# Five-tile chunks at two graphs' ends and after routed experts, and slot lists built on TensorE

**Profiler page.** One profiled execution on the slowest core, in us unless ns is written; L12 is line 12 of the kernel. 1 busy time (PEld: TensorE's weight loads), 2 busy tenths in 40 slices (PEclk: granted clock), 3 DMA queues, 4 the chain that ended last, 5 costly groups with the idle time before them and its releaser, 6 DMA issues. The chain is left out here.

```text
span 6574.1 us, 74488 instructions
## 1 busy us (share of the span) xinstructions
PE 4153.8 (63%) x19721; PEld 3180.9 (48%) x19721; DVE 3486.5 (53%) x9357; ACT 1778.9 (27%) x5559; POOL 3137.6 (48%) x2996
## 2 busy tenths in 40 slices
PE   3534664196388844439955788842499535888765
PEld 3323442175267634437743455522388413665554
DVE  7435667111588744652236888845011136888833
ACT  2013554021111011111104777721123102322211
POOL 0327773476477724756713555401677304555400
PEclk9986777598566665559976878765799767999877
DMA  2115441165355500111114656610466434555400
GB/s 79 52 38 132 127 129 50 38 202 159 92 145 144 139 11 13 20 13 36 25 53 143 187 172 184 172 49 21 116 203 203 122 74 127 150 142 143 106 11 25
DMA packets 445765, 665.14 MB, mean 101 GB/s; under 512 B 177436, under 2 KB 323458, under 8 KB 443069
## 3 DMA queue, kind: packets, MB, share of 16 engines
q0 software_dynamic: 154096, 354.45, 21.9%
q1 hardware_dynamic: 270464, 287.84, 14.4%
q10 hardware_dynamic: 20800, 18.09, 1.0%
HBM read 598.34 MB, written 61.67 MB: 100 GB/s over the span
## 5 line engine op out<-in xcount | busy, mean ns | idle before, releaser
L1939 POOL DMA_INDIRECT L2g_edges_other<-L2g_table,L2g_edges_picks x416 | 396.4, 953 | 553.3 <-PE L2g_edges_sum_ps L2104 232.7
L1939 POOL DMA_INDIRECT L3g_edges_other<-L3g_table,L3g_edges_picks x416 | 427.9, 1029 | 438.8 <-PE L3g_edges_sum_ps L2104 176.7
L1617 POOL DMA_INDIRECT L1g_edges_other<-L1g_rows,L1g_edges_picks x416 | 434.5, 1045 | 197.0 <-issue 108.5
L1939 POOL DMA_INDIRECT L0g_edges_other<-L0g_other,L0g_edges_picks x416 | 428.2, 1029 | 156.1 <-issue 114.3
L2039 ACT ACTIVATE L2g_edges_other<-L2g_edges_other 128x64 f32<-128x64 f32 x1664 | 402.3, 333 | 0.1
L1683 PE MATMUL L1g_edges_sum_ps<-L1g_edges_other,L1g_edges_hot 128*125 128x257 f32 x832 | 340.6, 571 | 86.0 <-DMA L1g_edges_other<-L1g_rows,L1g_edges_picks 72.6
L984 POOL DMA_INDIRECT L1f_gat_edges_other<-L1f_gat_other,L1f_gat_edges_record x256 | 249.6, 975 | 210.2 <-DMA L1f_gat_edges_record<-gate_records 129.2
L2104 PE MATMUL L2g_edges_sum_ps<-L2g_edges_other,L2g_edges_hot 128*125 128x260 f32 x832 | 334.5, 533 | 15.0 <-ACT L2g_edges_other L2039 7.3
L2104 PE MATMUL L0g_edges_sum_ps<-L0g_edges_other,L0g_edges_hot 128*125 128x264 f32 x832 | 292.3, 495 | 55.2 <-DVE all_XT L2275 36.7
L2104 PE MATMUL L3g_edges_sum_ps<-L3g_edges_other,L3g_edges_hot 128*125 128x272 f32 x832 | 277.7, 464 | 36.3 <-DVE all_XT L2275 22.6
L2039 ACT ACTIVATE L0g_edges_other<-L0g_edges_other 128x64 f32<-128x64 f32 x1248 | 299.2, 333 | 0.1
(11 more groups left out here) (931 smaller groups left out, 10398.6 us busy)
## 6 DMA issues: line engine op xcount, KB each, us to landing
L2f_experts_tiles_w1s<-in_L_ffn_W SPq DMA_DIRECT2D x34, 1024.0 KB
L2f_experts_tiles_w2s<-in_L_ffn_W SPq DMA_DIRECT2D x34, 1024.0 KB
L0f_experts_tiles_w1s<-in_L_ffn_W SPq DMA_DIRECT2D x34, 512.0 KB, 5.1
L0f_experts_tiles_w2s<-in_L_ffn_W SPq DMA_DIRECT2D x34, 512.0 KB, 4.4
L2g_edges_kinds<-to_dst_types SPq DMA_DIRECT2D x26, 512.0 KB
L0g_edges_hot_t<-to_dst_local_rows SPq DMA_DIRECT2D x13, 1000.0 KB
L2g_edges_hot_t<-to_dst_local_rows SPq DMA_DIRECT2D x26, 500.0 KB
L3g_edges_hot_t<-to_src_local_rows SPq DMA_DIRECT2D x26, 500.0 KB
```

The lines of the kernel that those rows point to most:

```text
L1617: pool.indirect_dma_start(other[h][:, k, 0:width], None, table, bass.IndirectOffsetOnAxis(ap=picks[h][:, k:k + 1], axis=0)).then_inc(gathe ...
L1939: pool.indirect_dma_start(other[h][:, k, 0:rows_w], None, table, bass.IndirectOffsetOnAxis(ap=picks[h][:, k:k + 1], axis=0)).then_inc(gath ...
```

**Old kernel.**

| | before |
|---|---|
| time, median of 3 | 6572.72 us |
| profiled execution: time, span | 6575.88 us, 6574.1 us |
| TensorE busy | 4153.8 us (63%) |
| VectorE busy | 3486.5 us (53%) |
| GpSimd busy | 3137.6 us (48%) |
| ScalarE busy | 1778.9 us (27%) |
| granted TensorE clock, mean | 0.773 |

**Computes.**

```python
# layer 0's experts (layer 2's alike: softmax weights, hidden 1024)
_, idx = jax.lax.top_k(x @ Wg + bg, 2)
mf = jax.nn.one_hot(idx, 8).sum(axis=-2)
h = gelu(einsum('td,edh->teh', x, W1) + b1[None], approximate=False)
out = einsum('ted,te->td', einsum('teh,ehd->ted', h, W2) + b2[None], mf)

# layer 1's graph, behind x = layernorm(x)
msg = (t1[src] + feat[src] * feat[dst] @ W2) / scale[:, None]   # t1 = feat @ W1
embed = where(in_cnt > 0, t1 + segment_sum(msg, dst), 0) + b
embed = leaky_relu(embed, 0.01)
x = x + embed / maximum(norm(embed), 1e-12)

# layer 2's graph, its end
msgs = where(deg > 0, segment_sum(w * V[src], dst), V)
y = msgs @ Wo + bo + node_features
x = x + layernorm(y) * gamma + beta
```

**Change tried.** The slots' lists are no longer scattered to DRAM: VectorE marks each place's lane and tile as one-hot rows, and 50 TensorE products sum the node's tile number and lane into PSUM, from which VectorE writes the list in SBUF. The experts' answers are fetched in chunks of five tiles, both answers of each, and each chunk is added, normalised, and either transposed (ahead of layer 3's graph) or scaled and stored as the edges' table (layer 1's graph). The ends of layer 1's and layer 2's graphs each become one stage, in which VectorE, TensorE, ScalarE, and in layer 2 GpSimd, work on chunks of five tiles side by side. The diff, cut to its core:

```diff
+CHUNK = 5
+CHUNKS = NT // CHUNK
...
-            self.route(name, hots, gates, count, tiles, rows, ids, place, share, tile_expert)
-            self.expert_tiles(name, tiles, tile_expert, rows, ids, answers, w1, b1, w2, b2, scale, shift, aside)
...
+                for c in range(CHUNKS):
+                    for k in range(2):
+                        for t in range(CHUNK * c, CHUNK * (c + 1)):
                             pool.indirect_dma_start(
...
+                                back[:, k, t, :], None, answers,
+                                bass.IndirectOffsetOnAxis(ap=place[:, k, t:t + 1], axis=0)).then_inc(fetched[c], 16)
...
+                for c, at in enumerate(chunk):
+                    here = range(CHUNK * c, CHUNK * (c + 1))
+                    dve.wait_ge(fetched[c], 16 * 2 * CHUNK)
+                    for k in range(2):
...
+                        for t in here:
+                            own.fire(stt(out=X[:, t, :], in0=back[:, k, t, :], scalar=share[:, k, t:t + 1],
+                                         in1=X[:, t, :], op0=ALU.mult, op1=ALU.add))
                     own.join()
...
+                    for t in here:
+                        own.fire(nc.vector.bn_stats(stats[:, t, :], X[:, t, :]))
...
+                    for t in here:
+                        own.fire(nc.vector.bn_aggr(mv[:, t, :], stats[:, t, :]))
...
+                    own(nc.vector.tensor_scalar_add(rstd[:, at], mv[:, at, 1], 1e-5))
+                    dve.sem_inc(var_ready, 1)
+                    dve.wait_ge(sd_ready, c + 1)
+                    own(nc.vector.reciprocal(rstd[:, at], sd[:, at]))
+                    for t in here:
+                        nc.vector.tensor_scalar(XH[:, t, :], X[:, t, :], mv[:, t, 0:1], rstd[:, t:t + 1],
+                                                ALU.subtract, ALU.mult).then_inc(normal, 1)
+                    if scaled_rows is not None:
+                        dve.wait_ge(normal, CHUNK * (c + 1))
+                        nc.vector.tensor_tensor(tab[:, at, :], XH[:, at, :],
+                                                bc(self.isout[:, at].unsqueeze(2), (NP, CHUNK, D)), ALU.mult).then_inc(made, 1)
...
+                    for c, at in enumerate(chunk):
+                        sp.wait_ge(made, c + 1)
+                        sp.dma_start(rows[:, at, :], tab[:, at, :]).then_inc(stored, 16)
...
+            else:
...
+                    for t in range(NT):
+                        pe.wait_ge(normal, t + 1)
...
+                        for k in range(KC):
+                            last = nc.tensor.transpose(tp[t % 4][:, NP * k:NP * (k + 1)], XH[:, t, 128 * k:128 * (k + 1)],
+                                                       self.ident[0:NP, 0:NP])
+                        last.then_inc(turned, 1)
...
-                sp.wait_ge(blank_made, 1)
-                sp.dma_start(ids.rearrange("(p k) w -> p (k w)", p=128), blank[:]).then_inc(blanked, 16)
...
+                    pe.wait_ge(marked, c + 1)
+                    for t in range(NT):
+                        last = nc.tensor.matmul(nodes_ps[:].rearrange("p q k -> p (q k)"), hot_low[:, c, t, :],
+                                                node_of[:, c, t].rearrange("p q k -> p (q k)"),
+                                                start=(c == 0 and t == 0), stop=(c == 1 and t == NT - 1))
+                last.then_inc(listed, 1)
...
+                for c in range(2):
+                    own.fire(tt(hot_high[:, c], bc(highf[:, c, :].unsqueeze(2), high_shape),
+                                bc(lanes[:, 0:highs].unsqueeze(1), high_shape), ALU.is_equal))
+                    own(tt(hot_low[:, c], bc(lowf[:, c, :].unsqueeze(2), low_shape),
+                           bc(lanes[:].unsqueeze(1), low_shape), ALU.is_equal))
+                    own.fire(ts(node_of[:, c, :, 1, :], hot_high[:, c], self.lane[0:NP, 0:1], None, ALU.mult))
+                    own(tt(node_of[:, c, :, 0, :], hot_high[:, c],
+                           bc(self.lo_values[0:NP, :].unsqueeze(2), high_shape), ALU.mult))
+                    dve.sem_inc(marked, 1)
...
-            @block.gpsimd
...
-                for c in range(2):
-                    for t in range(NT):
-                        pool.indirect_dma_start(
-                            ids, bass.IndirectOffsetOnAxis(ap=place[:, c, t:t + 1], axis=0),
-                            self.number[:, t:t + 1], None).then_inc(listed, 16)
-                pool.wait_ge(listed, 16 * 2 * NT)
...
+                dve.wait_ge(listed, 1)
+                own(ts(nodes_by_tile[:], nodes_ps[:, 0, :], float(NP), None, ALU.mult))
+                own(tt(all_nodes[:], nodes_by_tile[:], nodes_ps[:, 1, :], ALU.add))
...
-                sp.dma_start(all_nodes[:], ids_v).then_inc(all_in, 16)
...
-            self.project("L1g_proj", [
-                ([(self.XT, w1[:]), (mixed_t, w2[:])], None, [(slice(0, D), lambda t: total[:, t, :], lambda ap: ap)])],
-                aside=lambda pool, r: self.scatter_gate(pool, r, self.by_gate.cols - GATE_LAST, self.by_gate.cols))
...
+                @block.gpsimd
+                def _(pool):
+                    prepare, some = self.scatter_gate(pool, r, self.by_gate.cols - GATE_LAST, self.by_gate.cols)
+                    prepare()
+                    some(0, GATE_LAST)
...
+                    def mix(c):
+                        at = slice(CHUNK * c, CHUNK * (c + 1))
+                        own(tt(nodes[:, at, :], sums[:, at, 0:D], bc(self.isout[:, at].unsqueeze(2), shape), ALU.mult))
+                        tt(total[:, at, :], self.XH[:, at, :], nodes[:, at, :], ALU.add).then_inc(mixed, 1)
+                        tt(sums[:, at, 0:D], self.XH[:, at, :], nodes[:, at, :], ALU.mult).then_inc(mixed, 1)
+                    own.fire(nc.vector.tensor_scalar_min(has[:], sums[:, :, D], 1.0))
+                    mix(0)
+                    mix(1)
+                    dve.wait_ge(loaded, 48)
+                    for c in range(CHUNKS):
+                        here, at = range(CHUNK * c, CHUNK * (c + 1)), slice(CHUNK * c, CHUNK * (c + 1))
+                        for t in here:
+                            dve.wait_ge(projected, t + 1)
+                            stt(out=total[:, t, :], in0=ps[t % 4][:, 0:D], scalar=has[:, t:t + 1], in1=b[:],
+                                op0=ALU.mult, op1=ALU.add).then_inc(evicted, 1)
...
+                        for t in here:
+                            dve.wait_ge(evicted, t + 1)
+                            leaked.append(own.fire(stt(out=total[:, t, :], in0=total[:, t, :], scalar=0.01,
+                                                       in1=total[:, t, :], op0=ALU.mult, op1=ALU.max)))
+                        for t in here:
...
+                            own.fire(stt(out=nodes[:, t, :], in0=total[:, t, :], scalar=1.0, in1=total[:, t, :],
+                                         op0=ALU.mult, op1=ALU.mult, accum_out=square[:, t:t + 1]))
...
+                        dve.sem_inc(square_ready, 1)
+                        if c + 2 < CHUNKS:
+                            mix(c + 2)
+                        dve.wait_ge(root_ready, c + 1)
...
+                        for t in here:
+                            own.fire(stt(out=self.X[:, t, :], in0=total[:, t, :], scalar=norm[:, t:t + 1],
+                                         in1=self.X[:, t, :], op0=ALU.mult, op1=ALU.add))
...
+                    def turn(t):
+                        pe.wait_ge(mixed, 2 * (t // CHUNK + 1))
+                        if t >= 2:
+                            pe.wait_ge(copied, t - 1)
+                        for j in range(2 * KC):
...
+                            last = nc.tensor.transpose(tp[t % 2][:, NP * j:NP * (j + 1)], src[:, t, 128 * k:128 * (k + 1)],
...
+                    def multiply(t):
+                        pe.wait_ge(copied, t + 1)
+                        if t >= 4:
+                            pe.wait_ge(evicted, t - 3)
+                        for j in range(2 * KC):
...
+                            last = nc.tensor.matmul(ps[t % 4][:, 0:D], both_t[t % 4][:, j, :], w[:, k, :],
...
+                    for t in range(NT):
+                        turn(t)
+                        if t == 2:
+                            pe.wait_ge(loaded, 48)
+                        if t >= 2:
+                            multiply(t - 2)
+                    multiply(NT - 2)
+                    multiply(NT - 1)
...
+                        for c in range(CHUNKS):
+                            if t == min(CHUNK * c + 7, NT - 1):
...
+                                act.wait_ge(square_ready, c + 1)
+                                nc.scalar.activation(root[:, at], square[:, at], ACT.Sqrt).then_inc(root_ready, 1)
...
+                    for c, at in enumerate(chunk):
+                        sp.dma_start(v[:, at, :], table_v[:, at, 0:D]).then_inc(v_in[c], 16)
+                        if c == 0:
...
```

(192 more changed lines are left out.)

163 lines of the change are left out of this document (70 added, 93 removed).

**Forecast.** Stages were taken to run one after another, one engine at a time setting the pace. Savings of 110 (routers) + 45 + 17 (answers) + 116 (ends) = 288 us gave 6285 us, range 6220 to 6345.

**After the run.** New time over old: 0.9517, so faster.

The changed kernel takes 6248.44 us in the median of four runs (6247.26 to 6268.38), the kernel before 6570.58 us beside it: a ratio of 0.9517, 95% interval 0.9505 to 0.9529, or 322 us less. The execution that was profiled is the longest of the four, 6268.38 us, with a span of 6266.7 us, so differences between the two traces add up to 307 us, not 322.

What follows compares the result with a forecast made beforehand.

Steps and rivals of the forecast that it cites:

- Routers: Layers 0 and 2: VectorE one-hot passes, products and eviction, some 25 us, replace GpSimd's scatters, saving 55 us each, 110 together.
- The 80: Layer 0's router before the change: GpSimd's 50 scatters from 1215.0 to 1289.8 us, then the list loaded back by 1302.
- Answers: Fetching stays GpSimd's 77 us, normalising hides behind it except the last chunk's: 45 us saved in layer 0, 17 before layer 3.
- Layer 1's end: Engines overlap, leaving the busiest engine plus filling: about 100 us instead of 158, GpSimd's 35 us of scatters beside; 58 saved.
- Layer 2's end: Engines overlap, leaving the busiest engine plus filling: 93 us instead of 151, 58 saved.
- The way to the other side: Fetches slowed to 2.061 us, ends gaining nothing, one-hot passes at four times their estimate: 6596 us; slower by over 0.2%: 0.01.

**Why the prediction was right, and where its sum was not.**

It said 6285 us (6220 to 6345); the kernel takes 6248.4, 322 us less than before where 288 were forecast. The main cause of the gain is that GpSimd's 50 scatters per router, and the list's way through DRAM, left the path between routing and expert products: the kernel before with only the slots' lists built on TensorE took 6432.2 us, 138.5 less than before. The changed kernel with both graphs' ends put back as separate stages took 6368.1 us, 120 more. The answers' part, by subtraction, is the remaining 64.

- Routers: 55 us each were forecast, some 25 us of VectorE passes and products in place of 80. The mechanism was right, and this term was mis-sized: from the cast of the places to the first expert product it is 38.1 us instead of 103.9 in layer 0 and 40.2 instead of 106.2 in layer 2, 66 each. The 80 ended too early, and so did the reading that the list was back by 1302 us. Its load was issued at 1298.8 us, after the last scatter had landed and a stage for the biases had run, and its first column could be copied at 1306.4, 93 us after the cast; the first weights' load behind it in the queue held its issue for 4.74 us where 0.37 is usual. The new way took 21 us from cast to list, not 25, and the first gather followed 7 us later, where it followed the copy by 1 us before.
- Answers: 45 us in layer 0 and 17 ahead of layer 3's graph were forecast, 43.8 and 17.7 came: from the first fetch to the next stage's start it is 104.4 us instead of 148.2, and 94.3 instead of 112.0. Fetching keeps GpSimd's 77 us, and the last chunk's work and store follow it in 27 us. With a single chunk of 25 tiles these stretches were 55 and 32 us longer: that is the overlap.
- Layer 1's end: about 100 us in place of 158 were forecast; the window that answers to it is 80, and from its first VectorE instruction to the root of the next normalisation it is 87.7 us instead of 162.3, which is 74.6 less, not 58. In the window VectorE's 63 us and TensorE's 57 overlap nearly fully, 17 us of filling (time in which the busiest engine waits) instead of the 30 allowed for, and VectorE has less to do than the 70 us counted. TensorE, busy 57 of 80 us instead of 60 of 158, was granted 0.91 there instead of 0.68, close to its 2.4 GHz level.
- Layer 2's end: 58 us were forecast, 39.7 came, 124.0 us instead of 163.7 from the last edge product to the root of the next normalisation; this step of the sum failed. It took the busiest engine, VectorE with 79 us, plus 14 of filling, 93 us, and left out that VectorE and GpSimd block one another. The window came to 114, with VectorE busy for 81 and idle for 33. That the 81 is close to the 79 is luck: with GpSimd's three passes left out, VectorE's own work there takes 58.3 us, as the change had taken passes from it, and blocking put 22.7 back. The trace has VectorE instructions of 3.1 and 4.15 us that take 0.48 and 1.49 otherwise, each begun during a GpSimd pass. Without the passes they were gone and the 124.0 us fell by 24.5, to 99.5; the kernel's median fell by 14, to 6234.5. That kernel's window of 89 is near the forecast's 93, but by other terms, as 31 us of it are idle. Of the 33 idle us, 19.9 are two waits for chunks of v, the longer 12.4 us, for a chunk whose load queues behind weights and the first chunk of X; 17.8 us of these waits stay without GpSimd's passes.
- The block itself: the Trainium skill, page "SBUF — State Buffer", section "Who interferes with whom", states that a VectorE instruction with two SBUF inputs contends with a GpSimd instruction that reads SBUF, and that the ports the two share are an exclusive lock; the trace agrees, with 4.15 us for 1.49, and with a GpSimd pass of 4.14 us for 2.88 to 3.06 that came second. VectorE's reads from PSUM (425 ns at most) and its statistics (419) were not stretched; the variance's addition, with one input, was once (2.56 us for 0.17), and the same section lists that kind of instruction among those that can take the shared ports.
- The ends' two errors, +17 and -18, cancel by luck, the routers' +22 stays, and the last 14 us lie in no stretch: the changed kernel's profiled execution was 20 us longer than its median, that of the kernel before 5 us, and untouched stages vary by 30 us between executions.
- The way to the other side, to 6596 us, did not come about. It had fetches slowed to 2.06 us each by work beside them; their median stayed 1.19 us, with single ones up to 2.37. It had the ends gain nothing, with TensorE at half clock; they gained 114 us, and the granted clock rose in both, from 0.68 to 0.91 and from 0.61 to 0.65. It had one-hot passes at four times their estimate of 3.4 us for 3200 values; they took 3.48.

**What to carry to other kernels.**

Look between two busy stages for an engine that issues one small transfer after another while all others wait: what depends on it starts only when the last has landed and been read back, so count to the first use, not to the last issue. Merging stages and passes gave more at the graphs' ends (70 of 114 us) than cutting them into chunks (44), but where a slow producer delivers piece by piece, as the fetches do, the chunks are the whole gain. Before giving GpSimd elementwise work beside VectorE, look in the trace whether VectorE's instructions of that time stretch to the end of GpSimd's: then the two add instead of overlapping, as for about 22 us at layer 2's end.

**What the runs showed of the hardware.**

VectorE's passes hold up GpSimd's indirect DMAs in turn, which was not foreseen. With one chunk of 25 tiles, layer 1's end has these lines in its timeline:

```profile
2259.08 6.82 DVE L3574 TENSOR_TENSOR L1g_ends_nodes<-L1g_sums,all_isout 125x6400 f32<-125x6400 f32 x1
...
2263.97 2.81 POOL L652 DMA_INDIRECT gate_records<-L1g_ends_gate_pairs,L1g_ends_gate_place  x1 [3.44 <-DMA L1g_ends_gate_pairs<-gate_pairs]
2265.93 6.83 DVE L3575 TENSOR_TENSOR L1g_ends_total<-all_XH,L1g_ends_nodes 125x6400 f32<-125x6400 f32 x1
2267.09 6.52 POOL L652 DMA_INDIRECT gate_records<-L1g_ends_gate_pairs,L1g_ends_gate_place  x1 [0.30 <-issue]
2272.67 6.82 DVE L3576 TENSOR_TENSOR L1g_sums<-all_XH,L1g_ends_nodes 125x6400 f32<-125x6400 f32 x1
2273.91 6.41 POOL L652 DMA_INDIRECT gate_records<-L1g_ends_gate_pairs,L1g_ends_gate_place  x1 [0.30 <-issue]
...
2280.62 0.96 POOL L652 DMA_INDIRECT gate_records<-L1g_ends_gate_pairs,L1g_ends_gate_place  x1 [0.30 <-issue]
```

A scatter that takes 0.96 us a little later takes 6.5 while passes with two SBUF operands follow one another, and each of the three held ones ends 0.8 to 0.9 us after the pass in which it began. With chunks of five tiles the passes are 1.5 us; the first three scatters, 1.38, 1.18 and 1.08 us, end as far behind theirs, and the 35 there take 1.07 us each. No run left these passes out.

VectorE and GpSimd hold one another at the larger size as well: in the same kernel, at layer 2's end, an addition over 25 tiles took VectorE 20.26 us instead of 6.8, begun with 13.6 us of a GpSimd pass still to go.

The loads of v and X in layer 2's end, 640,000 bytes a chunk in one queue, hold their issue for 5.1 to 5.8 us each once the queue is busy, where the first takes 0.26 us. By estimate, 640,000 bytes in 5.5 us, that is some 115 GB/s, and the chunks' order in the queue sets when each can be used.
